# A windowed-attention and gelu network: ScalarE copies turned q, and the order of a step is laid anew

## The chip, the cores and the metric

One core of a Trainium2 chip runs the whole program. The metric is device time in microseconds of one execution. TensorE (PE), VectorE (DVE), ScalarE (ACT), GpSimd (POOL) and SyncE (SP, transfers only) each take their instructions in order, and wait for one another by semaphores.

## The reference

Sixteen sequences of 512 tokens of 128 features. A first stage (RMS norm, a recurrence per state channel, a projection) makes a value that is added at the end. Then come two layers, each of

```python
h = shift_token(x); q, k, v = split(h @ wqkv, 3)     # 8 heads of 64
q = l2norm(q) * qs; k = l2norm(k) * ksc; q, k = rotary_xpos(q, k)
sim = (8 q) . k over the window of 64 tokens and the one before, masked
x = x + (softmax(sim) @ v) @ wo
h = layernorm(shift_token(x)); a, g = split(h @ w1 + b1, 2)
x = x + (a * gelu(g)) @ w2 + b2                       # 341 hidden
```

All in float32; products are made of rounded high parts and rests (hi and lo), three matmuls each.

## The kernel before, in words

`first_pass` makes the normalised input of all sequences; `layer_steps` is what the change is about. It runs 34 steps: 32 for 16 sequences in two layers, and two that empty the pipeline. Step s works on three sequences at once: it projects q, k, v of the four tiles of 128 tokens of sequence s (tiles 0 to 3), does most of the attention of s - 1, and the output projection, layer norm and hidden layer of s - 2. Layer 1 has, beside that, the turn of x and the add of the result.

A tile's way: `project_q`, `project_k`, `project_v` (PE, into the banks p_q, p_key, p_v); `square` (ACT); `rotate` (DVE, into the one buffer rot); `sum_squares`, `clip` (DVE); `log_norms`, `first_norms` (ACT: a logarithm and an exponential); `inverse_norms`, `add_turns`, `normalise` (POOL, into qk_n); `turn_q` and `turn_k` (PE: transposes into p_t and p_k); `copy_q` (p_t to qT) and `copy_k` (p_k to kT); `scores` (PE, p_s: for it qT and kT must be there and both exponentials of the tile before be done); for each half g of the heads `maxima`, `subtract` (DVE, below), `turn_scores` (PE), `exp` (ACT, probs), `weigh` (PE, into p_o and p_k), `weighed_mean` (DVE, o_tok); then `turn_o` (PE, p_t), `copy_o`, `round_o` (ACT), `rest_of_o` (POOL). Before the change `copy_q` is VectorE's, at L977.

The hidden layer of s - 2: `project_out`, `add_to_x`, `turn_h2`, `copy_h2`, `statistics`, `variances`, `inverse_deviation`, `layernorm`, `turn_hn`, `round_hn`, `rest_of_hn`; then for each of three blocks of 114, 114 and 113 hidden rows `hidden(.., j, 1)` (PE, p_v), `gelu` j (ACT, L875), `hidden(.., j, 0)` (PE, p_t), `gated_values` (DVE), `round_gated` (ACT), `rest_of_gated` (POOL); `weigh_hidden`, `add_ffn`. The bank p_v is shared by the projections of v, the gates of the hidden blocks, both output projections and the turn of h2; p_t by turned q, turned o and the other half of the hidden blocks.

ScalarE's gelu needs another table than its logarithm and exponential. `preload_act_table_set(EXP_TABLES)` loads the latter's; a load of gelu's is put ahead of a gelu where the other table is in. Before the change a step has gelu 0 and 1, a preload (L921), log and exp of tile 1, gelu 2, a preload (L930), and then exponentials.

The order of each engine is written out in its function `step`: nothing else sets it. Waits such as `after_tile(pe, kT_ready, ..)` in TensorE's step guard buffers and banks; where s is a register, several are listed.

Of the kernel before, what the change touches and what calls it, by code (L numbers as in the profile page):

```python
# [493 lines left out]
def layer_steps(nc, ctx, acc_tok, out_tok, w):  # L494
# [181 lines left out]
    def _(pool):  # L676
# [69 lines left out]
        def step(s, layer):  # L746
            rest_of_o(s - 2, 2)
            add_turns(s - 1, 2)
            rest_of_o(s - 2, 3)
# [220 lines left out]

# [565 lines left out]
```

## Time and profile before

| | |
|---|---|
| time, median of 3 runs | 1492.03 us (1489.95 to 1494.12) |
| profiled execution | 1492.87 us, span 1491.1 us |
| TensorE, VectorE busy | 1333.2 us (89%), 1286.9 us (86%) |
| ScalarE, GpSimd busy | 1034.0 us (69%), 1081.7 us (73%) |
| granted TensorE clock, mean | 0.974 of full speed |

The busy time of TensorE has modelled ends: consecutive matmuls overlap, so the distance from one start to the next tells what a block costs. In the middle part of the span the clock is full.

### The profile page before, as it was taken

To read this page: it belongs to the slowest core of one execution; us is meant where nothing else is said; L and a number is where in the kernel's file an instruction comes from. 1 tells how busy PE (TensorE), PEld (TensorE's weight loads), DVE (VectorE), ACT (ScalarE), POOL (GpSimd) and SP (SyncE) were. 2 spreads that over 40 slices of the span, in tenths; PEclk is the share of its full clock that TensorE was granted. 3 is DMA by queue.
4 is the path that set the end of the run, shared out by engine and by line. 5 is a ranking of instruction groups with operands and counts; after the bars stand their busy time and mean duration, and the time that the engine had idled before them with its cause. 6 is when DMAs were issued, how large, how long until landed. Compare 5 with 4: busy or idle time off the path is not lost.

```text
span 1491.1 us, 41860 instructions
## 1 busy us (share of the span) xinstructions
PE 1333.2 (89%) x14296; PEld 1030.9 (69%) x14296; DVE 1286.9 (86%) x2594; ACT 1034.0 (69%) x1968; POOL 1081.7 (73%) x1212
## 2 busy tenths in 40 slices
PE   4657899999999999999999999999999999999974
PEld 2435777777777777777777777777777777777753
DVE  6765989999989888899999999999999999999962
ACT  4664677777777777877777777777776677768763
POOL 3474777777777778777777777877777777787741
PEclk9877999999999999999999999999999999999996
DMA  5312111101101101110111111111111111011100
GB/s 158 114 42 54 26 27 26 25 18 25 21 21 23 22 18 25 25 25 21 21 22 27 23 30 26 39 39 39 36 34 35 39 35 28 25 39 39 39 15 22
DMA packets 158418, 50.91 MB, mean 34 GB/s; under 512 B 122803, under 2 KB 157598, under 8 KB 158366
## 3 DMA queue, kind: packets, MB, share of 16 engines
q1 hardware_dynamic: 149918, 46.03, 13.0%
q10 hardware_dynamic: 8448, 4.20, 0.9%
q8 instruction: 31, 0.51, 0.1%
q14 instruction: 21, 0.17, 0.0%
HBM read 12.46 MB, written 8.39 MB: 14 GB/s over the span
## 4 chain that ended last, share of the span: by engine, by line
PE 62%; ACT 13%; issue 10%; DVE 3%; POOL 2%; ACTq 0%; DVEq 0%; POOLq 0%
PE p_s L1203 7%; PE p_s L1213 5%; PE p_o L1224 5%; PE p_k L1224 4%; PE p_t L1165 4%; PE p_s L1195 3%; ACT L921 3%; PE p_v L1247 2%; ACT g_hi L884 2%; PE p_t L1230 2%; PE p_k L1174 2%; PE p_q L1230 2%; PE p_v L1249 2%; PE p_v L1248 2%; PE p_q L1143 2%
## 5 line engine op out<-in xcount | busy, mean ns | idle before, releaser
L700 POOL TENSOR_TENSOR qk_n<-rot 128x1024 f32<-128x1024 f32 x128 | 306.2, 2392 | 37.3 <-DVE rot L952 37.3
L709 POOL TENSOR_TENSOR qk_n<-qk_n,rn 128x1024 f32<-128x1024 f32 x128 | 243.9, 1905 | 10.0
L717 POOL TENSOR_TENSOR oT_lo<-oT,oT_hi 128x512 fp32r<-128x512 f32 x128 | 164.3, 1283 | 44.3 <-ACT oT_hi L827 44.3
L804 ACT COPY kT<-p_k 128x512 f32<-128x512 f32 x128 | 75.0, 586 | 168.7 <-PE p_k L1174 168.6
L952 DVE TENSOR_TENSOR rot<-p_key,turns 128x1024 f32<-128x1024 f32 x128 | 156.0, 1219 | 38.1 <-ACT sq L788 34.9
L983 DVE TENSOR_REDUCE mx<-p_s 128x4 f32<-128x512 f32 x256 | 174.6, 682 | 7.3 <-PE p_s L1203 7.3
L990 DVE TENSOR_TENSOR below<-p_s,mx 128x512 f32<-128x512 f32 x256 | 172.0, 683 | 2.0
L952 DVE TENSOR_TENSOR rot<-p_q,turns 128x1024 f32<-128x1024 f32 x128 | 154.8, 1209 | 4.5 <-ACT sq L788 4.5
L962 DVE TENSOR_REDUCE ss<-sq 128x16 f32<-128x1024 f32 x128 | 154.8, 1209 | 0.6 <-ACT sq L788 0.6
L812 ACT ACTIVATE probs<-p_s 128x512 f32<-128x512 f32 x256 | 143.1, 599 | 15.3 <-PE p_s L1213 13.4
L1213 PE MATMUL p_s<-ident,below 128*128 128x128 f32 x1024 | 142.5, 274 | 6.6 <-DVE below L990 6.6
L820 ACT COPY oT<-p_t 128x512 f32<-128x512 f32 x128 | 76.8, 600 | 100.6 <-PE p_t L1230 100.5
L1213 PEld LDWEIGHTS p_s<-ident,below 128*128 128x128 f32 x1024 | 119.0, 140 | 28.6 <-DVE below L990 9.5
L1203 PE MATMUL p_s<-kT,qT 64*64 64x128 f32 x4096 | 133.5, 269 | 0.0
L1203 PEld LDWEIGHTS p_s<-kT,qT 64*64 64x64 f32 x4096 | 120.4, 133 | 9.2
L743 POOL TENSOR_TENSOR g_lo<-gated,g_hi 114x512 fp32r<-114x512 f32 x64 | 82.3, 1286 | 54.9 <-ACT g_hi L884 54.9
L1224 PEld LDWEIGHTS p_o<-v_mix,probs 128*64 128x64 f32 x1024 | 69.2, 137 | 50.9 <-issue 50.9
L1224 PE MATMUL p_o<-v_mix,probs 128*64 128x65 f32 x1024 | 86.0, 227 | 15.7 <-ACT probs L812 15.7
L1049 DVE SCALAR_TENSOR_TENSOR gated<-p_t,b,h_tok 114x512 f32<-114x512 f32 x64 | 48.1, 751 | 49.9 <-ACT h_tok L875 36.8
L977 DVE COPY qT<-p_t 128x512 f32<-128x512 f32 x128 | 87.1, 681 | 0.0
L1224 PE MATMUL p_o<-v_own,probs 128*64 128x65 f32 x1024 | 87.0, 228 | 0.0
L724 POOL TENSOR_TENSOR var_eps_f<-mv_f,epsilon 128x4 f32<-128x4 f32 x32 | 6.5, 203 | 110.6 <-DVE mv_f L1028 110.6
(187 smaller groups left out, 4117.8 us busy)
## 6 DMA issues: line engine op xcount, KB each, us to landing
v_mix<-v_own SPq DMA_DIRECT2D x224, 128.0 KB, 2.6
u<-in_u SPq DMA_DIRECT2D x16, 256.0 KB, 3.0
first_sums<-u ACTq DMA_DIRECT2D x16, 256.0 KB, 2.3
acc<-first_sums SPq DMA_DIRECT2D x16, 256.0 KB, 3.0
out<-acc SPq DMA_DIRECT2D x16, 256.0 KB, 2.7
wqkv_raw<-in_wqkv SPq DMA_DIRECT2D x2, 768.0 KB
w_raw<-in_w SPq DMA_DIRECT2D x2, 341.0 KB
wo_raw<-in_wo SPq DMA_DIRECT2D x2, 256.0 KB
```

What stands on the lines that cost most here:

```text
L700: nc.gpsimd.tensor_tensor(qk_n[:, r % 2].rearrange("p a (h d) -> p a h d", h=2), rot[:, 0].rearrange("p a (h d) -> p a h d", h=2), rot_swa ...
L709: nc.gpsimd.tensor_tensor(qk_n[:, r % 2], qk_n[:, r % 2], rn[:, r % 2].unsqueeze(2).to_broadcast([P, 2 * HEADS, DH]), ALU.mult).then_inc(q ...
L717: nc.gpsimd.tensor_tensor(oT_lo[:, :, at], oT[:, r % 2], oT_hi[:, :, at].bitcast(F32), ALU.subtract).then_inc(o_lo_ready, 1)
L812: nc.scalar.activation(probs[g][:, :, :].rearrange("p j c -> p (j c)"), p_s[g][:, :, :].rearrange("p j c -> p (j c)"), ACT.Exp, scale=QK_S ...
L952: nc.vector.tensor_tensor(rot[:, :, HEADS * part:HEADS * (part + 1), :], heads.unsqueeze(1).to_broadcast([P, 2, HEADS, DH]), w["turns"][:, ...
L962: nc.vector.tensor_reduce(ss[:, :, 0], sq[:, :, :], AX.X, ALU.add).then_inc(ss_sum, 1)
L977: nc.vector.tensor_copy(qT[:, :, :].rearrange("p j c -> p (j c)"), p_t[:, :]).then_inc(qT_ready, 1)
L983: nc.vector.tensor_reduce(mx[:, g, :], p_s[g][:, :, :], AX.X, ALU.max).then_inc(max_done[g], 1)
L990: nc.vector.tensor_tensor(below[g][:, :, :], p_s[g][:, :, :], mx[:, g, :].unsqueeze(2).to_broadcast([P, PAIRS, P]), ALU.subtract).then_inc ...
L1203: last = nc.tensor.matmul(p_s[g][own, j, :], qT[rows, j, own], kT[rows, j, at:at + P], start=False, stop=True, skip_group_check=True)
L1213: last = nc.tensor.transpose(p_s[g][:, j, :], below[g][:, j, :], w["ident"][:, :])
L1224: last = nc.tensor.matmul(p_oh[g][own, j, :], probs[g][:, j, own], v[:, r, 2 * j + g, :], start=True, stop=True, skip_group_check=True)
```

## The change

`copy_q` goes from VectorE to ScalarE: the same four copies a step, with the same waits. Each engine's step has a new order. On ScalarE the three gelus stand in one stretch, with no logarithm or exponential between them, and one of the two preloads in a step is gone. Some of the work passes the step's border: GpSimd's add of tile 2 and rest of o of tile 2, VectorE's rotate of tile 3 (k), means of tile 0 and maxima of tile 1, and TensorE's turns and weighings of scores of tile 0 stand earlier, in step s in place of the step after; ScalarE's copy of v of tile 3, round of o of tile 2 and norms of tile 2 stand later. The number and shapes of all other operations stay. SyncE's order stays.

The diff of the queues of GpSimd, ScalarE and VectorE:

```diff
@@ -744,10 +744,8 @@
                                     ALU.subtract).then_inc(gated_lo_ready[j], 1)
 
         def step(s, layer):
-            rest_of_o(s - 2, 2)
-            add_turns(s - 1, 2)
+            inverse_norms(s - 1, 2)
             rest_of_o(s - 2, 3)
-            inverse_norms(s - 1, 2)
             normalise(s - 1, 2)
             split_rest(s, layer)
             add_turns(s - 1, 3)
@@ -755,16 +753,18 @@
             inverse_norms(s - 1, 3)
             normalise(s - 1, 3)
             add_turns(s, 0)
+            rest_of_o(s - 1, 0)
             inverse_norms(s, 0)
             normalise(s, 0)
-            rest_of_o(s - 1, 0)
             add_turns(s, 1)
-            rest_of_o(s - 1, 1)
             rest_of_gated(s - 2, 0)
             rest_of_gated(s - 2, 1)
+            rest_of_o(s - 1, 1)
             inverse_norms(s, 1)
             normalise(s, 1)
             rest_of_gated(s - 2, 2)
+            add_turns(s, 2)
+            rest_of_o(s - 1, 2)
 
         run(pool, step)
 
@@ -803,6 +803,14 @@
             tile = slice(WIN + P * r, WIN + P * (r + 1))
             nc.scalar.copy(kT[:, :, tile], p_k[:, :].rearrange("p (j c) -> p j c", j=PAIRS)).then_inc(kT_ready, 1)
 
+        def copy_q(b, r):
+            if not there(b):
+                return
+            after_tile(act, q_turned, b, r)
+            after_tile(act, s_done[0], b, r - 1)
+            after_tile(act, s_done[1], b, r - 1)
+            nc.scalar.copy(qT[:, :, :].rearrange("p j c -> p (j c)"), p_t[:, :]).then_inc(qT_ready, 1)
+
         def exp(b, r, g):
 
             if not there(b):
@@ -884,58 +892,61 @@
             nc.scalar.copy(gated_hi[j][0:r], gated[0:r, j % 2]).then_inc(gated_hi_ready[j], 1)
 
         def step(s, layer):
+            round_o(s - 2, 2)
+            log_norms(s - 1, 2)
+            first_norms(s - 1, 2)
+            copy_v(s - 1, 3)
             copy_o(s - 2, 3)
-            round_o(s - 2, 3)
             copy_k(s - 1, 1)
             square(s - 1, 3, 1)
+            round_o(s - 2, 3)
             exp(s - 1, 0, 1)
             exp(s - 1, 0, 0)
+            copy_q(s - 1, 1)
             square(s - 1, 3, 0)
             split_rounded(s, layer)
+            copy_o(s - 1, 0)
+            exp(s - 1, 1, 0)
             copy_k(s - 1, 2)
+            copy_h2(s - 2)
+            square(s, 0, 1)
             log_norms(s - 1, 3)
+            exp(s - 1, 1, 1)
+            copy_q(s - 1, 2)
+            square(s, 0, 0)
             first_norms(s - 1, 3)
-            copy_h2(s - 2)
-            square(s, 0, 0)
-            exp(s - 1, 1, 0)
-            square(s, 0, 1)
-            exp(s - 1, 1, 1)
             copy_v(s, 0)
-            copy_o(s - 1, 0)
             layernorm(s - 2)
+            round_o(s - 1, 0)
             round_hn(s - 2)
-            round_o(s - 1, 0)
             copy_v(s, 1)
             square(s, 1, 1)
+            exp(s - 1, 2, 1)
+            copy_k(s - 1, 3)
+            copy_o(s - 1, 1)
             log_norms(s, 0)
-            copy_k(s - 1, 3)
             first_norms(s, 0)
             square(s, 1, 0)
-            copy_o(s - 1, 1)
             exp(s - 1, 2, 0)
-            exp(s - 1, 2, 1)
+            copy_q(s - 1, 3)
             gelu(s - 2, layer, 0)
             round_o(s - 1, 1)
             gelu(s - 2, layer, 1)
             round_gated(s - 2, 0)
-            act.preload_act_table_set(EXP_TABLES)
-            log_norms(s, 1)
-            first_norms(s, 1)
             square(s, 2, 1)
-            copy_k(s, 0)
             copy_v(s, 2)
             round_gated(s - 2, 1)
             square(s, 2, 0)
             gelu(s - 2, layer, 2)
             act.preload_act_table_set(EXP_TABLES)
+            log_norms(s, 1)
+            first_norms(s, 1)
+            copy_k(s, 0)
+            copy_o(s - 1, 2)
             exp(s - 1, 3, 0)
             exp(s - 1, 3, 1)
+            copy_q(s, 0)
             round_gated(s - 2, 2)
-            copy_o(s - 1, 2)
-            round_o(s - 1, 2)
-            copy_v(s, 3)
-            log_norms(s, 2)
-            first_norms(s, 2)
 
         act.preload_act_table_set(EXP_TABLES)
         act.wait_ge(zeroed, 6)
@@ -967,14 +978,6 @@
             after_tile(dve, ss_sum, b, r)
             after_tile(dve, rn_ready, b, r - 2)
             nc.vector.tensor_reduce(ss_clip[:, r % 2], ss[:, :, :], AX.X, ALU.max).then_inc(ss_ready, 1)
-
-        def copy_q(b, r):
-            if not there(b):
-                return
-            after_tile(dve, q_turned, b, r)
-            after_tile(dve, s_done[0], b, r - 1)
-            after_tile(dve, s_done[1], b, r - 1)
-            nc.vector.tensor_copy(qT[:, :, :].rearrange("p j c -> p (j c)"), p_t[:, :]).then_inc(qT_ready, 1)
 
         def maxima(b, r, g):
             if not there(b):
@@ -1069,59 +1072,55 @@
             nc.vector.tensor_tensor(acc[:, :], p_q[:, :], acc[:, :], ALU.add).then_inc(result_ready, 1)
 
         def step(s, layer):
-            rotate(s - 1, 3, layer, 1)
-            weighed_mean(s - 1, 0, 1)
+            subtract(s - 1, 1, 1)
+            subtract(s - 1, 1, 0)
+            rotate(s - 1, 3, layer, 0)
+            add_to_x(s - 2, layer)
             sum_squares(s - 1, 3)
-            maxima(s - 1, 1, 0)
-            rotate(s - 1, 3, layer, 0)
-            maxima(s - 1, 1, 1)
             clip(s - 1, 3)
-            subtract(s - 1, 1, 0)
-            add_to_x(s - 2, layer)
-            subtract(s - 1, 1, 1)
-            weighed_mean(s - 1, 0, 0)
-            copy_q(s - 1, 2)
             statistics(s - 2)
             variances(s - 2)
-            rotate(s, 0, layer, 0)
             rotate(s, 0, layer, 1)
             sum_squares(s, 0)
+            maxima(s - 1, 2, 1)
+            rotate(s, 0, layer, 0)
+            subtract(s - 1, 2, 1)
+            weighed_mean(s - 1, 1, 1)
             weighed_mean(s - 1, 1, 0)
-            weighed_mean(s - 1, 1, 1)
-            maxima(s - 1, 2, 1)
-            clip(s, 0)
             rest_of_hn(s - 2)
             maxima(s - 1, 2, 0)
-            copy_q(s - 1, 3)
+            clip(s, 0)
             subtract(s - 1, 2, 0)
-            subtract(s - 1, 2, 1)
             rotate(s, 1, layer, 1)
             rotate(s, 1, layer, 0)
             sum_squares(s, 1)
+            maxima(s - 1, 3, 0)
             gated_values(s - 2, layer, 0)
+            clip(s, 1)
+            subtract(s - 1, 3, 0)
             weighed_mean(s - 1, 2, 1)
-            clip(s, 1)
+            gated_values(s - 2, layer, 1)
             maxima(s - 1, 3, 1)
-            gated_values(s - 2, layer, 1)
+            weighed_mean(s - 1, 2, 0)
+            rotate(s, 2, layer, 1)
+            gated_values(s - 2, layer, 2)
             subtract(s - 1, 3, 1)
-            maxima(s - 1, 3, 0)
-            rotate(s, 2, layer, 1)
-            copy_q(s, 0)
-            subtract(s - 1, 3, 0)
-            weighed_mean(s - 1, 2, 0)
-            gated_values(s - 2, layer, 2)
             sum_squares(s, 2)
             rotate(s, 2, layer, 0)
+            clip(s, 2)
             weighed_mean(s - 1, 3, 0)
             weighed_mean(s - 1, 3, 1)
-            clip(s, 2)
+            maxima(s, 0, 1)
             maxima(s, 0, 0)
-            copy_q(s, 1)
-            maxima(s, 0, 1)
+            subtract(s, 0, 1)
             subtract(s, 0, 0)
             add_ffn(s - 2, layer)
-            subtract(s, 0, 1)
+            rotate(s, 3, layer, 1)
+            weighed_mean(s, 0, 0)
             add_result(s - 2, layer)
+            weighed_mean(s, 0, 1)
+            maxima(s, 1, 1)
+            maxima(s, 1, 0)
 
         nc.vector.memset(kT[:, :, 0:WIN], 0.0).then_inc(zeroed, 1)
         nc.vector.memset(v_own[:, :, :, DH:DH + 1], 1.0).then_inc(zeroed, 1)
```

TensorE's step after the change, with C for s, P for s - 1, F for s - 2, the number of the tile, and the waits left out (they guard the same banks and buffers as before):

```
scores P1, project_out F (0), project_q P3, project_out F (1, 2, 3), turn_o P0, turn_k P2,
turn_scores P1 g0, project_k C0, turn_h2 F, project_q C0, turn_scores P1 g1, turn_q P2, project_v C0,
scores P2, weigh P1 g0, project_k C1, project_v C1, weigh P1 g1, turn_hn F, turn_scores P2 g1,
turn_k P3, turn_o P1, project_q C1, hidden F 0 gate, turn_scores P2 g0, turn_q P3, weigh P2 g1,
project_k C2, scores P3, hidden F 0 up, hidden F 1 gate, weigh P2 g0, hidden F 1 up, project_v C2,
project_q C2, hidden F 2 gate, turn_scores P3 g0, hidden F 2 up, turn_k C0, project_v C3, turn_o P2,
project_k C3, turn_scores P3 g1, turn_q C0, weigh P3 g0, weigh P3 g1, scores C0, turn_o P3, turn_k C1,
weigh_hidden F, turn_scores C0 g1, turn_scores C0 g0, turn_q C1, weigh C0 g1, weigh C0 g0, turn_x2 F
```

Before, the step was:

```
turn_scores P0 g0, g1, project_q P3, weigh P0 g1, scores P1, project_out F, weigh P0 g0, turn_q P2,
turn_k P2, project_q C0, turn_h2 F, project_k C0, turn_scores P1 g0, g1, project_v C0, turn_o P0,
weigh P1 g0, g1, scores P2, project_v C1, turn_hn F, project_k C1, turn_q P3, turn_k P3, project_q C1,
hidden F 0 gate, turn_o P1, turn_scores P2 g0, g1, hidden F 0 up, weigh P2 g0, g1, scores P3,
hidden F 1 gate, hidden F 1 up, project_k C2, turn_k C0, project_v C2, turn_q C0, project_q C2,
hidden F 2 gate, turn_scores P3 g1, hidden F 2 up, turn_scores P3 g0, project_v C3, turn_o P2,
weigh P3 g0, g1, scores C0, turn_q C1, weigh_hidden F, turn_o P3, turn_k C1, project_k C3, turn_x2 F
```

## Rows read from the trace of the kernel before

**Rows 1.** The page: engine shares, and the chain's share by engine
```profile
PE 1333.2 (89%) x14296; PEld 1030.9 (69%) x14296; DVE 1286.9 (86%) x2594; ACT 1034.0 (69%) x1968; POOL 1081.7 (73%) x1212
...
PE 62%; ACT 13%; issue 10%; DVE 3%; POOL 2%; ACTq 0%; DVEq 0%; POOLq 0%
```

**Rows 2.** GpSimd at L736, two stretches: count, durations, first and last start
```profile
L736 POOL TENSOR_TENSOR h_lo<-xT,h_hi x8: 1092/1186/1297, 592.7 to 880.6; 128x512 fp32r<-128x512 f32 x8
...
L736 POOL TENSOR_TENSOR h_lo<-xT,h_hi x10: 1091/1283/1300, 922.0 to 1295.9; 128x512 fp32r<-128x512 f32 x10
```

**Rows 3.** Busy us by engine in one step's window; clock, DMA
```profile
599.86:640.99 41.13, 38.71 (x437) 30.40 (x436) 37.24 (x70) 29.98 (x58) 32.14 (x36) 1.00 0.10 22
```

**Rows 4.** Waits, 270 to 860 us: in total, times, longest
```profile
PE p_v L1273 <- ACT v_own L797: 12.3, 14, 0.9
...
PE p_o L1224 <- ACT probs L812: 7.0, 14, 0.5
PE p_v L1143 <- ACT h_tok L875: 7.0, 14, 0.5
...
PE p_s L1213 <- DVE below L990: 4.5, 14, 0.3
```

**Rows 5.** Timeline of TensorE: start, length, engine, line, operation, [idle before]
```profile
616.28 0.40 PE L1145 MATMUL p_q<-wqkv_hi,h_hi 128*128 128x512 f32 x1
617.54 0.49 PE L1273 MATMUL p_v<-hn_hi,w_lo 128*113 128x512 f32 x1 [0.87 <-ACT v_own L797]
...
619.46 0.60 PE L1213 MATMUL p_s<-ident,below 128*128 128x128 f32 x4
620.56 0.50 PE L1143 MATMUL p_v<-wqkv_lo,h_hi 128*128 128x512 f32 x1 [0.50 <-ACT h_tok L875]
...
621.40 0.66 PE L1230 MATMUL p_t<-ident,o_tok 128*128 128x128 f32 x4
622.56 0.24 PE L1224 MATMUL p_o<-v_mix,probs 128*64 128x65 f32 x1 [0.50 <-ACT probs L812]
...
629.97 0.66 PE L1213 MATMUL p_s<-ident,below 128*128 128x128 f32 x4 [0.32 <-DVE below L990]
```

**Rows 6.** Timeline of ScalarE in that step
```profile
609.82 1.28 ACT L875 ACT_TABLE_LOAD   x1
...
614.24 1.28 ACT L921 ACT_TABLE_LOAD   x1
...
617.88 0.62 ACT L788 ACTIVATE sq<-p_q 128x512 f32<-128x512 f32 x1
618.52 1.28 ACT L875 ACT_TABLE_LOAD   x1
619.82 0.69 ACT L875 ACTIVATE h_tok<-p_v,b 113x512 f32<-113x512 f32 x1
620.52 1.28 ACT L930 ACT_TABLE_LOAD   x1
621.82 1.09 ACT L812 ACTIVATE probs<-p_s 128x512 f32<-128x512 f32 x2
```

**Rows 7.** Groups by line, whole span: busy us, mean ns, idle before
```profile
L977 DVE COPY qT<-p_t 128x512 f32<-128x512 f32 x128 | 87.1, 681 | 0.0
...
L875 ACT ACT_TABLE_LOAD x64 | 82.1, 1283 | 1.1
...
L820 ACT COPY oT<-p_t 128x512 f32<-128x512 f32 x128 | 76.8, 600 | 100.6 <-PE p_t L1230 100.5
```

**Rows 8.** Timeline: tile 1 of q turned, copied, used
```profile
623.67 0.41 PE L1195 MATMUL p_s<-q_mask,ident_b 64*64 64x512 bf16 x4
...
624.88 0.66 PE L1165 MATMUL p_t<-ident,qk_n 128*128 128x128 f32 x4
...
625.62 0.68 DVE L977 COPY qT<-p_t 128x512 f32<-128x512 f32 x1
...
632.26 1.04 PE L1203 MATMUL p_s<-kT,qT 64*64 64x128 f32 x32
```

More of the change, by code:

```diff
@@ L1391, in step @@
             hidden(s - 2, layer, 0, 1)
+            turn_scores(s - 1, 2, 0)
+            after_tile(pe, oT_ready, s - 1, 1)
+            turn_q(s - 1, 3)
+            after_tile(pe, kT_ready, s - 1, 3)
+            weigh(s - 1, 2, 1)
+            after_tile(pe, rot_done[1], s, 1)
+            project_k(s, 2, layer)
+            scores(s - 1, 3)
             after_tile(pe, qT_ready, s - 1, 3)
[L1393 to L1396 removed]
             if isinstance(s, int):
[L1398 removed]
+                after_tile(pe, oT_ready, s - 1, 1)
+            if isinstance(s, int):
+                after_tile(pe, qT_ready, s - 1, 2)
             if isinstance(s, int):
@@ L1405, in step @@
             hidden(s - 2, layer, 0, 0)
+            after_step(pe, gelu_ready[0], s - 2)
+            hidden(s - 2, layer, 1, 1)
             after_tile(pe, o_ready[0], s - 1, 1)
             weigh(s - 1, 2, 0)
-            after_tile(pe, kT_ready, s - 1, 3)
-            weigh(s - 1, 2, 1)
-            scores(s - 1, 3)
-            after_step(pe, gelu_ready[0], s - 2)
-            hidden(s - 2, layer, 1, 1)
             after_step(pe, gated_ready[0], s - 2)
             hidden(s - 2, layer, 1, 0)
-            after_tile(pe, rot_done[1], s, 1)
-            project_k(s, 2, layer)
+            after_step(pe, gelu_ready[1], s - 2)
+            if isinstance(s, int):
+                after_step(pe, gelu_ready[0], s - 2)
+            if isinstance(s, int):
+                after_tile(pe, v_copied, s, 1)
+            project_v(s, 2, layer)
+            after_tile(pe, rot_done[0], s, 1)
+            project_q(s, 2, layer)
+            after_tile(pe, v_copied, s, 2)
+            if isinstance(s, int):
+                after_step(pe, gelu_ready[1], s - 2)
+            hidden(s - 2, layer, 2, 1)
+            turn_scores(s - 1, 3, 0)
+            after_step(pe, gated_ready[1], s - 2)
+            hidden(s - 2, layer, 2, 0)
             after_tile(pe, o_ready[1], s - 1, 2)
@@ L1474, in step @@
             if isinstance(s, int):
-                after_tile(pe, qT_ready, s, 0)
-            turn_o(s - 1, 2)
+                after_step(pe, gated_ready[1], s - 2)
+            if isinstance(s, int):
+                after_step(pe, gated_ready[0], s - 2)
+            if isinstance(s, int):
+                after_tile(pe, qT_ready, s - 1, 3)
+            turn_o(s - 1, 2)
+            after_tile(pe, rot_done[1], s, 2)
+            project_k(s, 3, layer)
+            turn_scores(s - 1, 3, 1)
+            after_tile(pe, oT_ready, s - 1, 2)
+            if isinstance(s, int):
+                after_step(pe, gated_ready[2], s - 2)
+            if isinstance(s, int):
+                after_step(pe, gated_ready[1], s - 2)
+            if isinstance(s, int):
+                after_step(pe, gated_ready[0], s - 2)
+            if isinstance(s, int):
+                after_tile(pe, qT_ready, s - 1, 3)
+            if isinstance(s, int):
+                after_tile(pe, oT_ready, s - 1, 1)
+            if isinstance(s, int):
+                after_tile(pe, qT_ready, s - 1, 2)
+            if isinstance(s, int):
+                after_tile(pe, oT_ready, s - 1, 0)
+            if isinstance(s, int):
+                after_tile(pe, qT_ready, s - 1, 1)
+            if isinstance(s, int):
+                after_tile(pe, oT_ready, s - 2, 3)
+            turn_q(s, 0)
             after_tile(pe, o_ready[0], s - 1, 2)
@@ L1501, in step @@
             turn_k(s, 1)
-            after_tile(pe, rot_done[1], s, 2)
-            project_k(s, 3, layer)
+            after_tile(pe, v_copied, s, 3)
+            if isinstance(s, int):
+                after_step(pe, gelu_ready[2], s - 2)
+            weigh_hidden(s - 2, layer)
+            turn_scores(s, 0, 1)
+            turn_scores(s, 0, 0)
+            after_tile(pe, oT_ready, s - 1, 3)
+            if isinstance(s, int):
+                after_tile(pe, qT_ready, s, 0)
+            turn_q(s, 1)
+            after_tile(pe, kT_ready, s, 1)
+            weigh(s, 0, 1)
+            after_tile(pe, o_ready[0], s - 1, 3)
+            if isinstance(s, int):
+                after_tile(pe, o_ready[0], s - 1, 2)
+            if isinstance(s, int):
+                after_tile(pe, o_ready[0], s - 1, 1)
+            weigh(s, 0, 0)
             after_tile(pe, rot_done[0], s, 2)
```

116 lines of the change are left out of this document (26 added, 90 removed).

## The prediction, made before the result was known

> **What bounds the kernel now.** I read the page's engine shares and chain of waits first, then the length of a step, the waits of the steady part, and last one step in order of time. TensorE is busy 89% of the span, VectorE 86%, ScalarE 69%, and 62% of the chain is TensorE [rows 1]; the shares alone can't say whether TensorE is short of time or of data. The step's length comes from the rest of h, written once a step by GpSimd: 592.7 to 880.6 us is 7 steps of 41.13 us in the first layer, 922.0 to 1295.9 is 9 steps of 41.54 us in the second [rows 2]. In one such step VectorE is busy 37.24 us, ScalarE 29.98, GpSimd 32.14, and TensorE 38.71 [rows 3], so nobody is full, and TensorE is nearest.
>
> Where TensorE stands is in the waits of 270 to 860 us, about 14 steps [rows 4]: each step it waits once for ScalarE's copy of v (12.3 / 14 = 0.9 us), once for a gelu (0.5), once for an exponential (0.5), once for VectorE's `below` (0.3). By the starts of its blocks it is a little more, as the modelled ends hide some: from the start of the last matmul of q at 616.28 to the next block at 617.54 is 1.26 us where a matmul of 512 columns otherwise takes 0.23, so 1.0 lost; the turn at 619.46 is followed at 620.56, 1.10 later where such a turn costs 0.36, so 0.74 lost; from 621.40 to 622.56 is 1.16 where 0.53 is usual, 0.63 lost [rows 5]. The second turn of scores of tile 0 waits for `below` [last of rows 5]; it starts 0.93 after the first, which costs 0.38, so 0.55 more. That is 2.9, and about 3.0 us a step is idle. So TensorE's work laid end to end is 41.1 - 3.0 = 38.1 us a step, and no order of the same work goes below it except by saving some of its small issue gaps.
>
> Three of these four stalls have one source. ScalarE [rows 6]: the square at 617.88, a table load at 618.52, the third gelu at 619.82, a table load at 620.52, the exponentials at 621.82. Between 609.8 and 622.6 it runs four loads of 1.28 us each, at 609.82, 614.24, 618.52 and 620.52, and the copy of v that TensorE waits for stands behind the second.
>
> **ScalarE's and VectorE's shares.** Removed on VectorE: 4 copies of turned q a step at 681 ns [rows 7], 0.60 of it unshared since its operations overlap a little: -2.4 us, to some 34.8 us a step. Added on ScalarE: the same 4 copies from PSUM. The nearest row is its copy of turned o, same shape and source, 600 ns; where they follow one another they cost 0.5. So +2.0 to +2.4 us a step. Removed there: two loads (the load behind round_gated 0, and the second one for gelu), 2 x 1.28 = 2.6 us [rows 7]. ScalarE's sum is thus unchanged within 0.6 us, at about 30 us a step, and neither it nor VectorE is full. The value of the trade is only in what TensorE no longer waits for.
>
> The row's load takes 1283 ns, the operation after it starts 20 ns behind its end (618.52 + 1.28 to 619.82), and the one before it starts 0.64 earlier, its own length [rows 6]: a switch costs 1.3 us here. The Trainium skill (ScalarE: Activation LUTs, "What ACT_TABLE_LOAD costs") states the same load, and beside it a drain of some 1380 ns, 2.66 us in all for each switch. By that rule two switches would be worth 5.3 us of ScalarE and not 2.6, by an estimate from that page; the trace does not bear the drain out.
>
> **The new order on TensorE, walked with durations of rows.** The same blocks are issued, in another order, and I lay them from the first scores of a step: (spacings of starts of the same blocks in the step of [rows 5]) a projection 0.70 to 0.78 us, a turn 0.36 to 0.40, a weighing 0.54, scores 1.21 (623.67 to 624.88 [rows 8]), the output projection 2.9, the hidden weighing 2.2. Beside it go the other engines' queues in their new order, with 0.5 to 0.6 for an operation of 512 columns, 1.13 for one of 1024 on VectorE, and GpSimd's 2.4, 1.9 and 1.3. Places where someone comes late:
> - Tile 1, start of the step: turning q, two weighings, scores. Turn 0.55, copy 0.6, and ScalarE has only the second exponential ahead of the copy: 1.2 us against 1.5 of TensorE. No stall.
> - Tile 2: turning q, projecting v, scores. 1.2 us against 1.2, with an exponential just ahead on ScalarE: 0.15 us of stall.
> - VectorE between scores of tile 2 and the last `below` of tile 2: max 0.6, rotate 1.13, subtract 0.6, two means 1.1, rest of hn 0.6, max 0.6, clip 0.1, subtract 0.6, which is 5.3 us, against 5.6 on TensorE (10.8 to 16.4 in its own step). The rounding of hn and the copy of v come between; some 0.6 us of stall in front of turning o of tile 1 and projecting q of tile 1.
> - ScalarE from the copy of q of tile 3 to that of tile 0 of the next sequence: load, gelu, round, gelu, round, square, copy, round, square, gelu, load, log and exp, copies of k and o, two exponentials, copy of q. That is 2 x 1.28 + 3 x 0.69 + 11 others at 0.5 + 0.45, some 10.6 us, against 11 to 11.6 of TensorE between the same scores. It has two waits of about 0.5 in it, for TensorE. I get 0.1 to 0.3 us of stall. The copy of v is now before the load, and the third gelu is behind no load at all: 26.0 to 26.6 in this walk, where the projection that needs it comes at 27.2.
> - The rest comes before it is needed: `below` of tile 0 at 34.0 for the turn at 35.2, the low parts of gated 2 at 32.7 for 33.0, GpSimd's tile 0 at 20.8 for 26.9. The add of tile 2 and the rest of o of tile 2, moved on GpSimd to the step's end, are done at 36.3; the rotate of tile 3 that waits for that add comes at 36.0 and finds it at 35.0. GpSimd's sum of 32.1 stays.
> - The copy of v of tile 3 goes to the next step's head, and with it SyncE's transfer of 2.6 us; the weighing that reads it comes 20 us later. Cost nothing; without that cover it would be the 2.6.
>
> The walk gives 37.5 us, but its block costs sum to 36.5, where rows gave 38.1 for the packed step: the issue gaps of 0.15 to 0.3 in front of weighings and turns are missing, and the new order has about five places more where weighings and turns of scores stand apart. As TensorE gets slower by these, others' lateness shrinks. I take 38.1 + 0.3 = 38.4. Lower end: 37.8, no stall and 0.3 of issue gaps saved. Upper end: 39.5, 38.1 with all the walk's 0.95 and 0.45 more for splits. For the second layer 0.4 more, as before.
>
> **The sum.** 41.1 - 38.4 = 2.7 us a step, at about 30 full steps of 34 (the filling and emptying ones are bound by chains and get nothing): 81 us. The profiled execution is 1492.87 us (span 1491.1), so 1492 - 81 = 1411; the median shown is 0.84 below it. I predict 1410. By the ends: 3.3 x 30 = 99, 1393; 1.6 x 30 = 48, 1444.
>
> **Rivals.**
> - *Nearly gap-free* (1369 us). The stalls go and the order saves issue gaps well below the packed sum of before: 37.0 us a step, near the 36.5 of bare block costs, and 4.1 x 30 = 123. For it: VectorE and ScalarE both have over 3 us free. Against: the count of splits.
> - *The ring of gelus holds the step* (1460 us). In the ScalarE stretch above each gelu waits for a hidden block and each hidden block for the gelu before it. If each of its six handoffs is late by 0.25 us, 1.6 us come back: 40.0 a step, 1.1 x 30 = 33. For it: before, the chain runs through this stretch for 9 us (613.6 to 622.6). Against: four squares, roundings and copies lie between the gelus.
> - *Square drives out gelu's table* (1474 us). Both squares of tile 2 now lie between the second and third gelu; under gelu's table the trace shows copies and casts alone. Were two loads needed there, the third gelu would come 2.15 us later, so the step 40.5, and 0.6 x 30 = 18. Then the change doesn't have two loads a step.
> - *The copy of q ends the wait for scores: slower* (1533 us). Before, turned q of tile 1 is turned at 624.88, copied at 625.62 by VectorE and used at 632.26, 6 us of slack [rows 8]. After, the slack is 0 to 0.3, in an engine that takes its queue in order. Two operations of ScalarE ahead more than the walk has cost 1.0 us at each of four tiles, 4.0 a step; less the 2.7 that is +1.3 x 31 = 40 us. It decides from 0.7 us late per tile on. For it: slack gone at all four tiles. Against: in the walk only tile 2 has an operation in the way.
>
> **Chances.** Forecast 0.55, gap-free 0.11, ring 0.17, Square 0.05, slower 0.12. A difference under 0.3% (4.5 us) is about what measuring can't tell from none; between the cases little lies there: 0.04. Faster 0.84, slower 0.12. The forecast's own range is 1393 to 1444; for eight in ten it reaches over the gap-free case and the ring: 1368 to 1464.
>
> **What would show it.** The h_lo writes 38.4 us apart (37.8 to 39.5); two loads a step instead of four; no TensorE wait for v_own before the third hidden block, nor for the third gelu; copies of qT of 0.6 us on ScalarE, and little wait of the scores' matmuls for them; VectorE busy about 35 us a step. Wrong if TensorE waits for qT at every tile by over half a us, or for gelu's results by over one in total.

## The result, and the profile after

The changed kernel takes 1418.2 us (median of 4 runs, 1411.2 to 1422.4) against 1492.2 before: 0.950 of it, with a 95% interval of 0.947 to 0.952. Forecast was 1410, in a range of 1368 to 1464, with 81 us gained; 74 were. The profiled execution took 1422.4 us, the longest of the four.

The page of the changed kernel, engine shares and chain by engine, which answer to [rows 1]:

```profile
PE 1326.4 (93%) x14296; PEld 1047.1 (74%) x14296; DVE 1228.1 (86%) x2466; ACT 1007.0 (71%) x2030; POOL 1081.7 (76%) x1212
...
PE 87%; DVE 2%; issue 1%; POOL 1%; ACT 1%; ACTq 0%; DVEq 0%; POOLq 0%
```

TensorE goes from 89% to 93% of a shorter span, and the chain of waits is now 87% TensorE, where it was 62%; ScalarE's 13% of the chain have become 1%. VectorE's busy time falls from 1286.9 to 1228.1 us: 58.8 us, less than the 87.1 of its copies of q [rows 7], since busy time counts once what overlaps (taken one by one, VectorE's operations fall by 93 us).

GpSimd's h_lo in the first and in the second layer, count and first and last start (as [rows 2]); then one step from VectorE's first maxima to the same in the next, busy time by engine (as [rows 3]):

```profile
L736 POOL TENSOR_TENSOR h_lo<-xT,h_hi x12: 1092/1190/1293, 377.3 to 803.2; 128x512 fp32r<-128x512 f32 x12
...
L736 POOL TENSOR_TENSOR h_lo<-xT,h_hi x11: 1092/1268/1292, 881.6 to 1273.2; 128x512 fp32r<-128x512 f32 x11
...
599.95:638.67 38.72, 38.55 (x437) 30.91 (x437) 35.46 (x66) 29.28 (x60) 32.10 (x37) 1.00 0.11 24
```

377.3 to 803.2 us is 11 steps of 38.72 us, 881.6 to 1273.2 is 10 of 39.16, against 41.13 and 41.54. So 2.4 us a step are gained, over 29 steps from about 182 us on 68.5 us: h_lo starts at 181.62 and at 1379.0 before, at 183.42 and at 1312.3 after. The rest of the 70.5 us between the two profiled executions lies in the emptying end (112.1 before, 108.3 after) less 1.8 lost in filling.

Of the waits of TensorE's matmuls between 270 and 820 us (4 groups of 28.7 us in that window before, the same as [rows 4] in a longer one) one is left, of 0.2 us. Beside it there are short waits of its weight loads, a kind that stood there before too (21.5 us in the largest row): waiter, releaser, us in total, times, longest:

```profile
PEld p_s L1194 <- issue: 15.0, 42, 0.5
...
PEld p_k L1223 <- issue: 10.4, 44, 0.4
PEld p_o L1223 <- issue: 10.0, 42, 0.4
...
PEld p_v L1272 <- ACT v_own L797: 5.8, 14, 0.4
PEld p_q L1142 <- DVE hn_lo L1038: 3.2, 15, 0.2
...
PE p_s L1194 <- issue: 0.2, 1, 0.2
```

ScalarE in the stretch of gelus, in order of time, start and length, which answers to [rows 6]:

```profile
624.28 0.59 ACT L812 COPY qT<-p_t 128x512 f32<-128x512 f32 x1
624.89 1.28 ACT L883 ACT_TABLE_LOAD   x1
626.18 0.69 ACT L883 ACTIVATE h_tok<-p_v,b 114x512 f32<-114x512 f32 x1
...
628.18 0.69 ACT L883 ACTIVATE hn<-p_v,b 114x512 f32<-114x512 f32 x1 [0.80 <-PE p_v L1274]
...
629.28 0.60 ACT L788 ACTIVATE sq<-p_key 128x512 f32<-128x512 f32 x1
630.39 0.59 ACT L797 COPY v_own<-p_v 128x512 f32<-128x512 f32 x1 [0.51 <-PE p_v L1144]
...
631.39 0.60 ACT L788 ACTIVATE sq<-p_q 128x512 f32<-128x512 f32 x1
632.01 0.69 ACT L883 ACTIVATE h_tok<-p_v,b 113x512 f32<-113x512 f32 x1
632.72 1.28 ACT L941 ACT_TABLE_LOAD   x1
634.01 0.22 ACT L842 ACTIVATE log_ss<-ss_clip 128x16 f32<-128x16 f32 x1
```

One load at 624.89 and one at 632.72. The copy of v at 630.39 waits for TensorE, not behind a load, and the third gelu at 632.01 follows the square of q of tile 2 with no load between. The copies of q take 586 ns here (681 on VectorE before, 600 assumed).

### The profile page after: what moved, and what is told of

Same layout as the page of the kernel before. It is cut to its first block, busy times and chain, and to the rows that moved or that the text cites. A ratio compares the mean times of both kernels' runs of the same rounds, so it can differ in the third digit from the quotient of the medians.

```text
span 1420.6 us, 41775 instructions
## 1 busy us (share of the span) xinstructions
PE 1326.4 (93%) x14296; PEld 1047.1 (74%) x14296; DVE 1228.1 (86%) x2466; ACT 1007.0 (71%) x2030; POOL 1081.7 (76%) x1212
## 4 chain that ended last, share of the span: by engine, by line
PE 87%; DVE 2%; issue 1%; POOL 1%; ACT 1%; ACTq 0%; DVEq 0%; POOLq 0%
PE p_s L1202 8%; PE p_s L1212 8%; PE p_k L1223 5%; PE p_o L1223 5%; PE p_t L1229 4%; PE p_t L1164 4%; PE p_k L1173 4%; PE p_s L1194 3%; PE p_key L1142 3%; PE p_v L1246 3%; PE p_q L1142 3%; PE p_t L1272 2%; PE p_v L1247 2%; PE p_v L1248 2%; PE p_key L1143 2%; PE p_q L1229 2%
## 5 line engine op out<-in xcount | busy, mean ns | idle before, releaser
L986 DVE TENSOR_REDUCE mx<-p_s 128x4 f32<-128x512 f32 x256 | 169.7, 684 | 35.1 <-PE p_s L1202 34.8
L820 ACT ACTIVATE probs<-p_s 128x512 f32<-128x512 f32 x256 | 148.1, 600 | 33.9 <-PE p_s L1212 33.8
L788 ACT ACTIVATE sq<-p_q 128x512 f32<-128x512 f32 x128 | 76.7, 599 | 114.1 <-PE p_q L1144 113.9
L1212 PE MATMUL p_s<-ident,below 128*128 128x128 f32 x1024 | 148.7, 273 | 3.1 <-DVE below L993 3.0
L1212 PEld LDWEIGHTS p_s<-ident,below 128*128 128x128 f32 x1024 | 122.8, 140 | 27.1 <-issue 2.8
L828 ACT COPY oT<-p_t 128x512 f32<-128x512 f32 x128 | 77.0, 601 | 58.8 <-PE p_t L1229 58.8
L736 POOL TENSOR_TENSOR h_lo<-xT,h_hi 128x512 fp32r<-128x512 f32 x32 | 38.0, 1188 | 70.3 <-ACT h_hi L781 70.3
L797 ACT COPY v_own<-p_v 128x512 f32<-128x512 f32 x128 | 75.5, 590 | 20.7 <-PE p_v L1144 17.6
L1223 PEld LDWEIGHTS p_k<-v_mix,probs 128*64 128x64 f32 x1024 | 69.8, 138 | 22.2 <-issue 22.2
L1223 PE MATMUL p_k<-v_own,probs 128*64 128x65 f32 x1024 | 85.8, 227 | 0.0
```

The lines of the kernel that those rows point to most:

```text
L820: nc.scalar.activation(probs[g][:, :, :].rearrange("p j c -> p (j c)"), p_s[g][:, :, :].rearrange("p j c -> p (j c)"), ACT.Exp, scale=QK_S ...
L986: nc.vector.tensor_reduce(mx[:, g, :], p_s[g][:, :, :], AX.X, ALU.max).then_inc(max_done[g], 1)
L1212: last = nc.tensor.transpose(p_s[g][:, j, :], below[g][:, j, :], w["ident"][:, :])
L1223: last = nc.tensor.matmul(p_oh[g][own, j, :], probs[g][:, j, own], v[:, r, 2 * j + g, :], start=True, stop=True, skip_group_check=True)
```

## The experiments

All steps below are distances of h_lo between 340 and 820 us, as above (41.14 us for the kernel before, 38.72 for the changed one). C, P, F are s, s - 1, s - 2.

### The copies of q alone, in the old order

```diff
 ScalarE:  + copy_q(s-1, 2) ahead of copy_k(s-1, 2);  + copy_q(s-1, 3) ahead of copy_k(s-1, 3)
           + copy_q(s, 0) behind copy_v(s, 2);        + copy_q(s, 1) behind first_norms(s, 2)
 VectorE:  - the four copy_q
```

> The order of before, with one thing done: ScalarE makes the four copies of turned q, at the places of its queue where their turns come. The step of before is 41.13 us, with 3.0 us of TensorE stalls. Theory (the stalls stand behind ScalarE's table loads): VectorE's 2.4 us a step are not on the path, and ScalarE's copies come into a queue that TensorE already waits for, so no gain: 41.0 to 42.0 us a step, 1490 to 1520 us. Rival (VectorE at 90% was what held the step): -1 us or more a step, 1460 us or less.

1498.5 us, 1.0034 of before (interval 1.0019 to 1.0049): a little slower. The step is 41.35 us. Busy time in 270 to 820 us, by engine (TensorE, its weight loads, VectorE, ScalarE, GpSimd), and TensorE's first waits:

```profile
270.00:820.00 550.00, 513.42 (x5821) 405.50 (x5823) 467.69 (x870) 426.03 (x817) 426.14 (x484) 1.00 0.10 23
...
PE p_v L1143 <- ACT h_tok L883: 12.7, 13, 1.0
...
PE p_v L1273 <- ACT v_own L797: 11.3, 13, 0.9
```

VectorE falls from 499.0 of these 550 us before to 467.7, 85%, and nothing is gained. The wait for a gelu, 6.5 us before in this window, is 12.7: the copy of q of tile 0 now stands ahead of the third gelu's load. VectorE at 90% was not what held the old step.

### Two loads alone, in the old order

```diff
 ScalarE:    round_gated(s-2, 0)
-            preload, log_norms(s, 1), first_norms(s, 1)
             square(s, 2, 1) ... gelu(s-2, 2), preload
+            log_norms(s, 1), first_norms(s, 1)
             exp(s-1, 3, 0)
```

> The order of before, with two table loads a step in place of four: the preload and the logarithm and exponential of tile 1 go behind the third gelu. Theory: the copy of v comes 1.7 us earlier and the third gelu 2.6 us or more, so the three stalls of 1.0, 0.74 and 0.63 go; the norms of tile 1 come some 6 us later and turning q of tile 1 waits for them by 1 us or so: 1 to 2 us a step less, 1430 to 1460 us. Rival (VectorE): no more than 0.5 us a step, 1475 us or more.

1444.6 us, 0.968 of before (0.965 to 0.971). The step is 39.41 us. What TensorE waits for:

```profile
PE p_o L1223 <- ACT probs L812: 5.7, 14, 0.4
PE p_s L1212 <- DVE below L989: 4.4, 14, 0.3
PE p_t L1164 <- POOL qk_n L709: 4.4, 14, 0.3
```

The waits for the copy of v and for the gelu are gone. The one for the exponential stays (0.4 us a step), though it was expected to go: the exponentials now stand behind the remaining load and the logarithm and exponential of tile 1. That for `below` stays too, and one of 0.3 us for turned q's norms has come, since the norms of tile 1 are late; it was expected at 1 us. So 1.7 us of the 2.4 a step come with this edit, which takes two loads out and puts the norms of tile 1 later.

### Both, in the old order

The two diffs above together.

> Both edits in the order of before: two loads a step, and copies of q on ScalarE. If the new order is needed for the gain, it stays near the run with two loads alone (1430 to 1470 us) and the rest to 1418 is the order's. If the two edits alone make the gain, 1418 to 1425 us.

1442.65 us, 0.9655 (0.962 to 0.969), with a step of 39.28 us. That is 0.1 us a step better than the loads alone, which the times don't tell apart. The last 0.56 us a step come with the new order. The medians differ by 24 us, but not all of it is the order's: between the two profiled executions the 29 steps give 15 us, and 6 us lie ahead of them (h_lo of the third sequence starts at 189.52 us here and at 183.42 in the changed kernel).

### The new order with VectorE's copies

```diff
 ScalarE:  - the four copy_q
 VectorE:  + copy_q(s-1, 2) behind variances(s-2);   + copy_q(s-1, 3) behind rotate(s, 1, 1)
           + copy_q(s, 0) behind rotate(s, 2, 0);    + copy_q(s, 1) behind add_ffn(s-2)
```

> The new kernel with one thing undone: VectorE makes the four copies of q, behind variances, rotate k of tile 1, rotate q of tile 2 and add_ffn. VectorE's sum goes from 34.8 to 37.2 of 38.7 us. Theory: TensorE is full at 38.7 us a step, and VectorE has now 1.5 us of slack but little of it where q is needed, so 0.5 to 2 us a step lost, 1435 to 1480 us. Rival (the place of the copy is indifferent, only loads count): within 0.2 us a step, 1412 to 1425 us.

1452.2 us, 0.973 (0.969 to 0.976), a step of 39.73: 1.0 us a step worse than the changed kernel. Busy time by engine and the two rows of waits that have grown:

```profile
270.00:820.00 550.00, 539.47 (x6056) 427.83 (x6049) 518.75 (x952) 379.98 (x760) 445.23 (x502) 1.00 0.11 24
...
PEld p_s L1194 <- issue: 23.3, 54, 0.9
...
PE p_s L1194 <- issue: 8.0, 16, 0.5
```

VectorE is at 518.75 of 550 us, 94%. The scores of a tile now wait at their first matmul, 8.0 us in 16 times, where this was 0.2 once. With two loads a step in all four, the steps are 39.41 us (old order, VectorE copies), 39.28 (old, ScalarE), 39.73 (new, VectorE) and 38.72 (new, ScalarE). Neither the copies' place nor the new order is worth anything by itself; together they are worth 0.7 us a step. VectorE's share doesn't tell this: in the old order with two loads it is as full, 518.54 of 550 us, and taking the copies off it brings 0.1. The new order was laid for this division, and places that I chose for VectorE's copies are not the best there may be; the 34 us are an upper bound of what moving them brings.

### The new order with four loads

```diff
 ScalarE:    round_gated(s-2, 0)
+            preload
```

The third gelu then gets its own load again.

> The new kernel with one preload more a step, behind round_gated 0, so that the third gelu needs its own load again: four loads a step. This is also what the rival of Square driving out gelu's table would have looked like. By the sum of the prediction the third gelu comes 2.15 us later and the step is 1.5 to 2.1 us longer: 1460 to 1480 us. If loads were hidden, no change (1418 us).

1486.2 us, 0.995 (0.993 to 0.998). The step is 40.73, 2.0 longer, as the prediction's sum for a table driven out had it (2.1); the time lies above the 1460 to 1480 that were expected. TensorE waits:

```profile
PE p_v L1273 <- ACT v_own L797: 10.8, 14, 0.8
...
PE p_v L1143 <- ACT h_tok L883: 7.1, 14, 0.5
```

Both waits of the old kernel are back, 0.8 and 0.5 us a step. Nearly all of the 74 us hangs on the two loads, in this order too: 68 us. Two loads of 1.28 us, 2.57 together, cost 2.0 us of step, so 1.0 each. The Trainium skill (ScalarE: Activation LUTs, "What ACT_TABLE_LOAD costs") puts a drain of some 1380 ns beside each load. The trace has no room for one: in the changed kernel the load at 624.89 starts 0.02 us behind the end of the copy of q (624.28 + 0.59), and the gelu at 626.18 starts 0.01 behind the load's end.

### A later q

```diff
 ScalarE, in copy_q, ahead of the copy:
+            for k in range(2):
+                nc.scalar.copy(idle_out[:, k], w["turns"][:, 0, 0:2])     # 128x512, read by nobody
```

> The new kernel with two more copies of 512 columns on ScalarE (to a buffer that nobody reads) ahead of each copy of q, 1.0 us at each of four tiles. The rival of the prediction: turned q is on the path with no slack, so the step gets up to 4 x 1.0 less the slack of 0.35 at three tiles, 2.5 to 4 us: 1495 to 1540 us. If TensorE has other work to hide it: under 1 us a step, under 1450 us.

1517.5 us, 1.016 of before (1.013 to 1.019); the step is 42.04, 3.3 longer. TensorE waits at the scores:

```profile
PE p_s L1197 <- issue: 33.0, 40, 1.1
...
PE p_s L1197 <- ACT qT L815: 9.7, 12, 1.1
```

42.7 us in the window of some 13 steps, 3.3 a step. The two copies put each copy of q 1.03 us later (610.98 to 612.01), 4.1 us in all. The blocks in front of the scores of tiles 1, 2, 3 and 0 grow by 0.68, 1.03, 0.71 and 0.80 us, so turned q has no slack at tile 2 and 0.35, 0.32 and 0.23 us at the others. The changed kernel's own trace says the same: its copies of q end 0.45, 0.10, 0.42 and 0.34 us ahead of these scores. The rival's mechanism is real: with 1.0 us more each, the kernel is slower than before. It did not come about because little stands ahead of the copy in ScalarE's queue when q's turn ends.

### Less work for TensorE

```diff
 TensorE, in project, for v alone:
-            matmul(dst, h_hi, wqkv_lo, start=True, stop=False)
             matmul(dst, h_lo, wqkv_hi, start=True, ...)
```

The product of the weights' rest with h is left out for v, so v is rounded more.

> The new kernel without the first of three matmuls (the rest of the weights by the high part of h) in each projection of v: 4 of 512 columns a step left out, 0.93 us of TensorE's work. Theory (TensorE is the bound at 38.7 us): most of it comes off, 0.6 to 0.9 us a step, 19 to 29 us, 1390 to 1400 us. Rival (a ring of two engines holds the step and TensorE only looks full): under 0.3 us a step, over 1408 us.

1407.2 us, 0.942 (0.939 to 0.945), a step of 38.34: 0.38 us less of the 0.93 that were left out. Neither theory's number: TensorE is not alone. The waits show where some went:

```profile
PE p_s L1195 <- ACT qT L812: 4.3, 14, 0.3
```

0.3 us a step before scores P2. The rest is found by the starts of blocks: from turn_h2 to project_q C1 it is 9.06 us in the changed kernel (612.26 to 621.32) and 9.00 here (606.67 to 615.67), although two projections of v lie between, 0.46 us less work.

### Pairs put together again

```diff
 TensorE:  turn_scores P1 g1 directly behind turn_scores P1 g0;  weigh P1 g1 directly behind weigh P1 g0
```

> The new kernel, with two pairs put together again on TensorE: weigh of tile 1 g1 behind g0, and turn_scores of tile 1 g1 behind g0. A turn of scores stands at 0.43 to 0.44 us alone and at 0.78 for two; a weighing at 0.61 to 0.73 alone and at 1.08 for two. If splitting is what makes the step 38.7 where 38.1 was the packed sum of before, it gains 0.2 to 0.3 us a step: 1409 to 1414 us. If the waits that the new order avoids come back (v of tile 0 and keys of tile 1 projected later or sooner), no gain or a loss up to 0.3 us a step.

1429.3 us, 0.957 (0.955 to 0.959): 11 us slower than the changed kernel, with a step of 39.10. The pair of turns costs 0.79 us, no less than the two apart (0.36 + 0.43); the pair of weighings costs 1.08, 0.15 less than apart (0.61 + 0.62). But project_v before scores P2 goes from 1.02 to 1.40 us. With the whole pair of turns ahead of it, turn_h2 comes 7.26 us behind scores P1 in place of 6.82. ScalarE waits 0.49 us for it with `copy_h2` at the head of its queue, the exponential and the copy of q of tile 2 behind it; VectorE waits 0.44 us at its statistics for that copy. From turn_h2 to project_q C1 it is 9.00 us (612.51 to 621.51), near the changed kernel's 9.06, although TensorE has less to do there: VectorE has no gap from the statistics on (see "Less work for VectorE"). So the step's 0.38 us is turn_h2's 0.44 less 0.06, and what the pair of weighings saves is lost in the same stretch. The expectation of a gain failed; the split of the turns pays for itself. The two pairs were not run one by one.

### An earlier q for scores P2

```diff
 TensorE:    turn_h2 F
+            turn_q P2
             project_q C0, turn_scores P1 g1
-            turn_q P2
 ScalarE:    square(s, 0, 1)
+            copy_q(s-1, 2)
             log_norms(s-1, 3), exp(s-1, 1, 1)
-            copy_q(s-1, 2)
```

> The new kernel with the turn and copy of q of tile 2 earlier: turn_q P2 behind turn_h2 (two blocks sooner), its copy behind the square of k of tile 0 (ahead of the logarithm and exp P1 g1). In the new step the projection of v before scores P2 takes 1.02 us where 0.78 is usual. If the copy of q causes that, scores P2 come 0.2 us sooner and the step is 38.5 in place of 38.7 us: 6 us less than the new kernel, near 1412 us. If the exponential beside it causes it, or VectorE's stretch behind, no change: 1416 to 1420 us.

1416.3 us, 0.949 (0.946 to 0.951), a step of 38.72: no change. The block before the scores still takes 1.02 us. The copy of q was no longer late, and the second exponential of tile 1, which scores P2 need too, ends at the same time. The next run shows it by name.

### The same, with less work for TensorE

> That same edit, and the first matmul of each projection of v left out (0.93 us of TensorE's work a step). With q late, leaving it out brought 0.38 us a step, 0.23 being lost at scores P2. If the wait for q of tile 2 is what held the rest: 0.6 us a step or more under the run with the early q alone, near 1393 us. If VectorE's and ScalarE's stretch behind scores P2 holds it: 0.4 us, near 1400 us.

1406.7 us, 0.943 (0.940 to 0.946), a step of 38.34: the same as without the early q, and 0.38 us under the run with the early q alone, which was the second theory's 0.4. Timeline of TensorE at the first block of scores P2:

```profile
607.69 0.41 PE L1195 MATMUL p_s<-q_mask,ident_b 64*64 64x512 bf16 x4 [0.31 <-ACT probs L820]
```

The exponential has taken the place of q's copy: 0.31 us for 0.30.

### Less work for VectorE

```diff
 VectorE, in maxima:
-            tensor_reduce(mx[:, g, :], p_s[g][:, :, :], ...)
+            tensor_reduce(mx[:, g, :], p_s[g][:, :, WIN:P], ...)
```

Maxima are taken over the own window alone.

> The new kernel with maxima taken over half the keys (the own window alone), which takes 8 x 0.27 = 2.1 us a step off VectorE. Theory: TensorE is the bound but for some waits; VectorE's stretch behind scores P2 holds turn_hn to turn_o P1 for 0.3 us or so: 0 to 0.3 us a step less, 1408 to 1418 us. Rival (VectorE still bounds the step): 1 us a step or more, under 1390 us.

1415.6 us, 0.949 (0.947 to 0.951), step 38.72: no change. VectorE is busy 477.3 us of 550 in place of 503.7. So VectorE as a sum does not bound the new step. It does in one stretch together with TensorE. VectorE in the changed kernel, start and length:

```profile
612.07 1.22 DVE L973 TENSOR_REDUCE ss<-sq 128x16 f32<-128x1024 f32 x1
...
613.52 0.87 DVE L1021 BATCH_NORM_STATS2 stats_f<-h_tok 128x6 f32<-128x128 f32 x4
...
614.84 1.23 DVE L963 TENSOR_TENSOR rot<-p_key,turns 128x1024 f32<-128x1024 f32 x1
615.98 1.21 DVE L973 TENSOR_REDUCE ss<-sq 128x16 f32<-128x1024 f32 x1
617.11 0.68 DVE L986 TENSOR_REDUCE mx<-p_s 128x4 f32<-128x512 f32 x1
617.71 1.21 DVE L963 TENSOR_TENSOR rot<-p_q,turns 128x1024 f32<-128x1024 f32 x1
618.84 0.68 DVE L993 TENSOR_TENSOR below<-p_s,mx 128x512 f32<-128x512 f32 x1
...
619.64 0.42 DVE L1003 TENSOR_TENSOR o_tok<-p_k,rden 128x256 f32<-128x256 f32 x1
...
620.58 0.69 DVE L1038 TENSOR_TENSOR hn_lo<-p_q,hn_hi 128x512 fp32r<-128x512 f32 x1
```

From the sum of squares at 612.07 to the end of the rest of hn at 621.27 it never stands idle; turn_h2 starts at 612.26 in this stretch, its copy is there when the statistics come at 613.52, and project_q C1 starts at 621.32, as soon as the rest of hn is done. With shorter maxima VectorE stands still there for a weighing (its `below` ends at 619.40 in that run and the reciprocal behind it starts at 619.52), and the distance from turn_h2 to project_q C1 is 9.05 us again (612.41 to 621.46). With less work for TensorE it is 9.00: there VectorE runs without a gap from 606.48 to the end of its rest of hn at 615.62. So two chains need the same 9.0 us in this stretch. One is VectorE's own queue. The other is TensorE's blocks up to turn_hn at 619.26, and behind them hn's rounding on ScalarE (619.96 to 620.55) and the rest of hn. In the changed kernel they meet: the rounding ends at 620.55, VectorE's last mean before the rest of hn at 620.61. Shortening one of them gives nothing there. That both together would shorten it was not run.

TensorE waits a little at the end of the stretch. Its turn_k P3, turn_o P1, and, for comparison, turn_o P2 and the projection behind it, in the changed kernel:

```profile
620.19 0.60 PE L1173 MATMUL p_k<-ident,qk_n 128*128 128x128 f32 x4
620.71 0.63 PE L1229 MATMUL p_t<-ident,o_tok 128*128 128x128 f32 x4
...
634.09 0.60 PE L1229 MATMUL p_t<-ident,o_tok 128*128 128x128 f32 x4
634.45 0.48 PE L1142 MATMUL p_key<-wqkv_lo,h_hi 128*128 128x512 f32 x1
```

turn_o P1 starts at 620.71, 0.10 us after the mean that it reads, and takes 0.61 us to the projection at 621.32, where turn_o P2 takes 0.36; turn_k P3 takes 0.52, where turn_k P2 takes 0.43. That is 0.3 us of waiting for VectorE.

### Both early

```diff
 TensorE:    turn_h2 F
+            turn_q P2, turn_scores P1 g1
             project_q C0
-            turn_scores P1 g1, turn_q P2
 ScalarE:    copy_h2(s-2)
+            copy_q(s-1, 2), exp(s-1, 1, 1)
             square(s, 0, 1), log_norms(s-1, 3)
-            exp(s-1, 1, 1), copy_q(s-1, 2)
```

> With q of tile 2 early, the scores of tile 2 came no sooner: the second exponential of tile 1 ends as late as the copy of q did. Here both are early: on TensorE turn_q P2 and turn_scores P1 g1 stand behind turn_h2, ahead of project_q C0, and on ScalarE the copy of q of tile 2 and exp P1 g1 go ahead of the square of k of tile 0. If the later of the two is what costs 0.24 us in front of scores P2, the projection before them falls from 1.02 to 0.78 us and the step from 38.72 to 38.5: 1408 to 1413 us. If the square, now 1.0 us later, holds VectorE's stretch behind, no change or a loss: 1416 us or more.

1424.1 us, 0.952 (0.949 to 0.955), a step of 38.84: no gain, a slight loss. TensorE around scores P2 in this kernel and then in the changed one, by the first matmuls of turn_h2, scores P2, turn_hn and of project_q C1:

```profile
618.15 0.60 PE L1229 MATMUL p_v<-ident,h 128*128 128x128 f32 x4
...
620.95 0.41 PE L1194 MATMUL p_s<-q_mask,ident_b 64*64 64x512 bf16 x4
...
625.02 0.66 PE L1229 MATMUL p_q<-ident,hn 128*128 128x128 f32 x4
...
627.31 0.50 PE L1142 MATMUL p_q<-wqkv_lo,h_hi 128*128 128x512 f32 x1
...
612.26 0.60 PE L1229 MATMUL p_v<-ident,h 128*128 128x128 f32 x4
...
615.22 0.41 PE L1194 MATMUL p_s<-q_mask,ident_b 64*64 64x512 bf16 x4
...
619.26 0.66 PE L1229 MATMUL p_q<-ident,hn 128*128 128x128 f32 x4
...
621.32 0.50 PE L1142 MATMUL p_q<-wqkv_lo,h_hi 128*128 128x512 f32 x1
```

Scores P2 come 2.80 us behind turn_h2 in place of 2.96: the wait in front of them is gone, as expected, and the projection takes 0.79 us. But project_q C1 comes 9.16 us behind turn_h2 in place of 9.06: VectorE's rotate waits 0.19 us for the square, which now stands behind two operations, and VectorE is full in that stretch. The second expectation held.

No run is faster than the changed kernel by more than can be told, except those that leave work out.

## Why the prediction was right

- *What bounds the kernel: right; shown for two of the three stalls.* Taking two loads away in the old order removes the waits for the copy of v and for the gelu and brings 1.7 us a step; putting two loads back in the new order, with nothing else changed, brings both waits back and costs 2.0. The wait for the exponential stayed without the two loads, at 0.4 of its 0.5 us, and went with the new order.
- *The trade between VectorE and ScalarE is worth nothing by itself: right* in the old order (0.2 us a step worse). In the new one it is worth 1.0 us a step. The prediction's "the value of the trade is only in what TensorE no longer waits for" says so, but had no number for it.
- *ScalarE's sum is unchanged within 0.6: nearly*, 29.98 us a step before and 29.28 after; GpSimd's 32.14 and 32.10. VectorE's 37.24 became 35.46 and not 34.8: four copies took 1.8 us off its busy time, not 2.4.
- *The walk of the new order*: 0.15 us of stall at tile 2, measured 0.24 (1.02 for 0.78). The third gelu was laid 26.0 us behind scores P1 and the projection that needs it at 27.2; they came at 26.6 (632.01 - 605.44) and 27.9. The stall in front of turn_o P1 and project_q C1 was laid at 0.6 us; VectorE's unbroken run shows that this was the right place, and the blocks there hold 0.3.
- *The step of 38.4 us: 0.3 too low, and nearer than its terms.* The mis-sized term is the 0.3 on top of the packed 38.1, for issue gaps and stalls together. By starts of blocks in one step, less the stalls that the prediction names, the eight weighings take 4.77 us against 4.51, the turns of scores 3.35 against 3.12, the turns of q 1.95 against 1.71, those of k and o 3.55 against 3.37, which is 0.9 together. Some 0.3 of it is the waiting for VectorE just shown, so 0.6 is the cost of issue. With the 0.24 in front of scores P2 about 0.6 us of the walk's 0.95 of stall are left. So 1.2 stood where 0.3 was put. All other blocks together are 0.4 shorter than before, although that 0.24 lies in them: the packed 38.1 held small waits of the old step that went too (project_v C1 took 1.05 us there and project_k C1 0.99, where 0.78 is usual). That the two errors cancel in part is luck.
- *Thirty steps: right in size.* 2.4 us at 29 steps and 2.0 us at the ends, between the profiled executions.
- *The rivals.* The step is far from the 37.0 us of the nearly gap-free case. Square did not drive gelu's table out: two loads a step, and its price if it had, 2.1 us a step, was confirmed by four loads at 2.0. The ring of gelus doesn't show: the third gelu ends at 632.70 and the projection that needs it starts at 633.30. Slower by a late q did not come, but 1.0 us more ahead of each copy cost 3.3 us a step, for a price of 4.0. Its turning point was put at 0.7 us per tile; with the slacks found, the 2.4 us gained are gone at an estimated 0.8 ((2.4 + 0.35 + 0.32 + 0.23) / 4).

## What to carry to other kernels

The share of an engine (VectorE 90%) did not tell what held the step; the operations that stood in a queue ahead of the awaited one did, and a table load is such an operation even on an engine that is idle a quarter of the time. When stalls go, add the issue cost of the new order to the packed work: turns and weighings cost about 0.6 us more in 38 for standing in another order. Moving the copies and laying the order anew were each worth nothing alone and 0.7 us a step together, so a part that a single run shows to be worthless may still be needed. Once one engine is 99% busy, look for stretches where a second one has no gap either, since there an edit to one of them gives nothing.

## What the runs showed of the hardware

The changed kernel, the one with an early q and the one with less work for VectorE have the same step of 38.72 us, yet the four runs of the changed kernel alone lie 11 us apart: 1411.2, 1414.7, 1421.8 and 1422.4 us, at a mean granted TensorE clock of 0.985, 0.978, 0.972 and 0.970. In the steps of the profiled executions the clock is 1.00; what it loses, it loses ahead of the full steps, in the first stage above all (0.77 between 30 and 120 us), and at the end (0.85 between 1330 and 1410 us). Busy time by engine between 30 and 120 us and, third from the end, the granted TensorE clock (1 is full), for three kernels whose first stage is the same (the changed one, the one with an early q, the one with both early):

```profile
30.00:120.00 90.00, 55.82 (x263) 36.67 (x262) 60.82 (x244) 51.05 (x107) 46.71 (x43) 0.77 0.30 90
...
30.00:120.00 90.00, 54.43 (x272) 35.72 (x271) 62.87 (x258) 54.69 (x115) 49.13 (x44) 0.83 0.30 91
...
30.00:120.00 90.00, 60.30 (x254) 37.85 (x254) 61.66 (x240) 52.77 (x112) 45.93 (x43) 0.72 0.29 87
```

At a granted clock of 0.77, 0.83 and 0.72 the first h_lo of the layers starts at 122.1, 118.8 and 126.9 us. TensorE is busy 60% to 67% of that stretch, and nearly all the time in the steps. The clock goes with most of the shift but not all: in the kernel with both edits in the old order it is 0.78 and h_lo starts at 126.5. That is 8 us of 1420 decided ahead of the part that was changed: a difference of one profiled execution to another below that size says nothing until the lengths of steps are compared.
